# Second attention: preparation of its first batch five feed-forward steps sooner, on another PSUM bank

**Trace summary.** The page is one execution under the profiler, slowest core; times in us unless marked ns, Lnnn a source line. Parts: engine busy times, 40 slices in busy tenths (PEclk is TensorE's granted clock), DMA queues, the critical chain, the costliest instruction groups (busy, mean ns, idle before and its releaser), DMA issues. The chain is left out here.

```text
span 1574.7 us, 55380 instructions
## 1 busy us (share of the span) xinstructions
PE 1482.3 (94%) x17644; PEld 1136.0 (72%) x17644; DVE 1205.6 (77%) x3356; ACT 1045.4 (66%) x2564; POOL 974.8 (62%) x1161
## 2 busy tenths in 40 slices
PE   3899999999999899978999999999999999998998
PEld 2444444444444389967888889888888889897997
DVE  6787888888888568866778878787788878774666
ACT  0376777777777788855767777777777777774332
POOL 5355556565655157775787778777887778762222
PEclk8799999999999999987999999999999999999999
DMA  7444444444444200022222222222222222200121
GB/s 190 135 121 129 121 135 127 128 127 129 134 121 127 56 31 30 33 77 69 84 78 79 68 87 74 78 70 83 78 81 79 67 87 74 75 30 28 60 67 50
DMA packets 175163, 137.77 MB, mean 87 GB/s; under 512 B 13868, under 2 KB 144056, under 8 KB 175096
## 3 DMA queue, kind: packets, MB, share of 16 engines
q1 hardware_dynamic: 174128, 136.30, 30.1%
q10 hardware_dynamic: 968, 0.60, 0.1%
HBM read 68.95 MB, written 54.79 MB: 79 GB/s over the span
## 5 line engine op out<-in xcount | busy, mean ns | idle before, releaser
L918 DVE TENSOR_REDUCE shifts<-bank 128x2 bf16<-128x512 f32 x1024 | 690.5, 688 | 171.4 <-PE bank L1067 168.1
L865 ACT ACTIVATE probs<-bank 128x512 f32<-128x512 f32 x1024 | 577.0, 594 | 122.3 <-PE bank L1053 118.0
L1015 PE MATMUL bank<-values,probs 64*128 64x129 f32 x8192 | 579.8, 277 | 3.9 <-DVE o_even L885 0.7
L1015 PEld LDWEIGHTS bank<-values,probs 64*128 64x128 f32 x8192 | 526.9, 188 | 31.1 <-issue 11.0
L1053 PE MATMUL bank<-stack 49*128 49x256 bf16 x2048 | 366.2, 274 | 9.4 <-DMA stack<-shift_rows 6.1
L1067 PE MATMUL bank<-stack 48*128 48x256 bf16 x2048 | 364.6, 276 | 10.7 <-DVE shifts L918 5.8
L666 POOL TENSOR_TENSOR values<-mix,v_in 128x1024 f32<-128x1024 f32 x128 | 302.1, 2361 | 0.0
L675 POOL TENSOR_TENSOR o_odd<-o_odd,scaled 128x256 f32<-128x256 f32 x224 | 163.5, 730 | 162.5 <-ACT scaled L789 162.2
L1053 PEld LDWEIGHTS bank<-stack 49*128 49x128 bf16 x2048 | 165.7, 95 | 94.8 <-ACT probs L865 35.7
L789 ACT ACTIVATE scaled<-bank,recips 128x128 f32<-128x128 f32 x448 | 138.0, 358 | 88.5 <-DVE recips L912 88.5
L1067 PEld LDWEIGHTS bank<-stack 48*128 48x128 bf16 x2048 | 157.4, 96 | 34.3 <-DVE shifts L918 18.4
(11 more groups left out here) (169 smaller groups left out, 2158.8 us busy)
## 6 DMA issues: line engine op xcount, KB each, us to landing
stack<-score_parts SPq DMA_DIRECT2D x64, 512.0 KB, 3.9
stack<-score_parts SPq DMA_DIRECT2D x256, 96.0 KB
score_parts<-parts SPq DMA_DIRECT2D x256, 64.0 KB, 2.1
score_parts<-parts SPq DMA_DIRECT2D x128, 96.0 KB, 2.3
score_parts<-parts SPq DMA_DIRECT2D x64, 192.0 KB, 2.3
x_in_f<-x_all SPq DMA_DIRECT2D x64, 128.0 KB, 2.0
score_parts<-parts SPq DMA_DIRECT2D x64, 128.0 KB, 2.3
x_in<-in_L_attn_x SPq DMA_DIRECT2D x32, 128.0 KB, 3.6
```

The source lines that it names most:

```text
L865: act.activation(probs[:, s % RING, :, :].rearrange("p t n -> p (t n)"), s2[s % 2][:, :], ACT.Exp, scale=scale).then_inc(exp_done, 1)
L918: dve.tensor_reduce(shifts[:, :, hf, col], s1_bank(s)[:, :].rearrange("p (t n) -> p t n", t=TILES), op=ALU.max, axis=AX.X, negate=True).th ...
L1015: return pe.matmul(pv_bank(h)[:, q * (D + 1):(q + 1) * (D + 1)], probs[rows, h % RING, t, q * P:(q + 1) * P], values[b.odd][rows, t, h, :] ...
```

**Starting point.**

| | us |
|---|---|
| time before, median of 3 runs | 1577.44 (1575.67 to 1577.63) |
| profiled execution, time | 1577.22 |
| profiled execution, span of the trace | 1574.7 |
| busy PE / DVE / ACT / POOL in the span | 1482.3 / 1205.6 / 1045.4 / 974.8 |
| mean granted TensorE clock | 0.975 |
| first feed-forward, its product lines, about | 545 to 696 |
| second attention, first score | 698.31 |

**Computes.**

```python
x = _layernorm(x + L0_attn(x))     # 16 heads of 8, rotary embedding, softmax, output projection
x = _layernorm(x + L0_ffn(x))      # x W_fc (ternary), gelu, layernorm over 512, W_proj (ternary)
x = _layernorm(x + L1_attn(x))     # layernorm, q = k, softmax, mixing of heads by W_x, W_out
x = _layernorm(x + L1_ffn(x))      # gate and up (384), silu, down

# L1_attn
h = _layernorm(x, ln_g, ln_b)
kv = h @ W_kv
qk, v = jnp.split(kv, 2, axis=-1)                # heads of 8
scores = jnp.einsum('bhqd,bhkd->bhqk', qk, qk)
a1 = jax.nn.softmax(scores, axis=-1)
a1 = jnp.einsum('gh,bhqk->bgqk', W_x, a1)
o1 = jnp.einsum('bhij,bhjd->bhid', a1, v)
return o1.transpose(0, 2, 1, 3).reshape(b, n, dims) @ W_out
```

**Modification.** The loop of the first feed-forward ends four steps sooner, at step n-8 instead of n-4 (n is 32), and the eight steps left are written out. The second attention begins there: its steps -4 and -3 run ahead of step n-8, and its step -2 runs after step n-8 on every engine but SyncE, where it runs after step n-5. Before, steps -4 and -3 ran after step n-4, and step -2 after n-3 (on GpSimd ahead of n-3). Step -1 keeps its place, behind step n-1. The attention's small products move from bank 0 to bank 6, which the first feed-forward does not use, and one of its two banks for second scores moves from bank 6 to bank 0. The second feed-forward's banks 0 and 6 are swapped in the same way. TensorE's and SyncE's waits at the seam move or fall away with the order.

```diff
-    def loop(self, first=FIRST):
+    def loop(self, first=FIRST, left=4):
-        with self.eng.Fori(first // 2, (self.n - 4) // 2) as half:
+        with self.eng.Fori(first // 2, (self.n - left) // 2) as half:
...
-    xt_bank, out_bank = core.bank[2], core.bank[0]
-    up_banks = tuple(tuple(core.bank[k] for k in ks) for ks in ((3, 5, 6), (7, 1, 4)))
+    xt_bank, out_bank = core.bank[2], core.bank[6]
+    up_banks = tuple(tuple(core.bank[k] for k in ks) for ks in ((3, 5, 0), (7, 1, 4)))
...
-    ffn0_.loop(4)
-    ffn0_.at(n - 4)
+    ffn0_.loop(4, left=8)
 
     attn1.begin(kind, eng)
 
-    final("tensor", ffn0_, xt_ready=n)
     attn1.at(-4, -3)
-
-    final("sync", attn0, s_in_psum=n * HEADS, stacked0=n * 16, stacked1=n * 16)
-    if kind == "gpsimd":
+    ffn0_.at(n - 8)
+
+    if kind == "sync":
+        ffn0_.at(n - 7, n - 6, n - 5)
+        final("sync", attn0, s_in_psum=n * HEADS, stacked0=n * 16, stacked1=n * 16)
         attn1.at(-2)
-        ffn0_.at(n - 3)
     else:
-        ffn0_.at(n - 3)
         attn1.at(-2)
-    ffn0_.at(n - 2, n - 1)
+        ffn0_.at(n - 7, n - 6, n - 5)
+    ffn0_.at(n - 4, n - 3, n - 2, n - 1)
 
     final("tensor", ffn0_, h_ready=n * 2)
     attn1.at(-1)
...
-        attn1 = attention(nc, core, 1, (2, 3, 5, 6, 7, 1, 4, 0), by_slot, places[3], before=ffn0_)
+        attn1 = attention(nc, core, 1, (2, 3, 5, 0, 7, 1, 4, 6), by_slot, places[3], before=ffn0_)
```

More of the change, by code:

```diff
@@ L1670, in program @@
     n = core.n
-    assert n % 2 == 0 and n >= 8
+    assert n % 2 == 0 and n >= 12
     def final(on_kind, phase, **counts):
```

**Predicted.** TensorE was taken to bound the steady first feed-forward and the second attention, with nothing full at the seam; 1.8 + 2.0 + 1.7 - 1.0 = 4.5 us gave 1572.9 us, range 1569.0 to 1576.5.

**Outcome.** About level: a run takes 0.3% less time than it did.

| | before | after |
|---|---|---|
| time, median of 13 runs each | 1577.44 us (1575.56 to 1582.38) | 1572.34 us (1568.59 to 1578.32) |
| ratio to before, 95% interval | | 0.997 (0.9958 to 0.9982) |
| span of the profiled execution | 1574.7 us | 1571.1 us |

The kernel became faster by 5.1 us, between 2.8 and 6.6 us by the interval.

What follows compares the result with a forecast made beforehand.

Steps and rivals of the forecast that it cites:

- 1.8 us for the stack: First score of the second attention: of its 2.45 us wait for the stack, 1.8 us come back, GpSimd's earlier idle time limiting it.
- 2.0 us for the last product's wait: Final product of the first feed-forward: its 3.14 us wait for square sums shrinks to about 1.1 us, giving 2.0 us.
- 1.7 us for its clock: Last products of the first feed-forward: the clock, 0.76 there, holds once the gap is gone, giving 1.7 us with the rest.
- 1.0 us for crowding ScalarE in the full stretch: Steady first feed-forward: ScalarE, with 0.5 us to spare per step, gets some 3 us at once; charged 1.0 us.
- The way to slower: Full stretch: ScalarE's lateness opens a gap, the clock halves for about two steps, some 8 us lost, 1580 us; slower 0.09.

**Why the prediction was right, and where its steps were off.**

The forecast was 1572.9 us from four terms: 1.8 us for the stack, 2.0 us for the last product's wait, 1.7 us for its clock, less 1.0 us for crowding ScalarE in the full stretch. Measured were 1572.34 us.

**The main cause.** The transfers of batch 0's parts to DRAM and back no longer stand ahead of the first score. With every engine in the new order and only SyncE held back from those transfers until the last up projection, the kernel took 1577.87 us, ratio 1.0000 (0.9984 to 1.0016) to the kernel before; TensorE waited 5.55 us for the stack, and the first score stood at 147.9 us after the first up projection (148.2 us before the change, 142.3 us with it). So without the earlier transfers there is no gain. They are not all of it: of the 5.9 us by which the first score came nearer, 3.4 us are the earlier end of the last feed-forward product (from 145.7 to 142.4 us) and the rest is the wait of 2.45 us for the stack. No run started the transfers early and left the product as it was; from these rows the estimate is that this alone would bring no more than the 2.45 us.

**The last product's shorter wait and its held clock were counted as gains of their own.** Their sizes were nearly right: the wait fell from 3.14 to 1.40 us (1.74 us, forecast 2.0), and the rest of the product, from its first matmul to its last, from 3.98 to 2.37 us (1.61 us, forecast 1.7). But they were not independent of the stack. With GpSimd's order alone changed in the kernel before, the product waited only 1.72 us and kept its clock, and the kernel was slower, 1.0027 (1.0011 to 1.0042), as the first score then waited 7.78 us for the stack, whose transfers had started 0.5 us later and landed later still. These 3.4 us count only once the stack is out of the way. The sum held because one change freed both; the forecast had named the waits, but not which of them ended last.

**The stack's 1.8 us.** The forecast gave back 1.8 of the 2.45 us, as GpSimd had been idle only 1.78 us ahead of batch 1's parts. The first score got all of the 2.45 us. Of these, 1.5 us lasted until the first of step 0's second scores, which came 16.25 us after the first score before the change and 17.17 us with it. It waits for its shift rows, which go through SyncE behind batch 1's transfers, and GpSimd, now without idle time, began those parts 3.04 us after the first score (697.08 to 700.12 us) instead of 2.35 us (698.31 to 700.66 us). The size was about right, and so was the reason that not all comes back.

**The charge of 1.0 us in the full stretch did not come.** The step with the preparation took 6.31 us on TensorE (664.31 to 670.62 us) and the next one 4.13 us again. This is the step of the forecast that failed: ScalarE was late, as forecast (VectorE waited 3.18 us for its squares), but the square sums were still ready 0.3 us before TensorE wanted them. The slack held only with GpSimd's new order: in the changed kernel with GpSimd's old order put back, the product waited 1.21 us there.

**A gain that was not forecast.** In step 0 of the second attention, ScalarE can load its table for the exponentials only after its last feed-forward work. Timelines of VectorE, TensorE and ScalarE in the kernel before, and then in the changed one:

```profile
700.41 5.56 DVE L918 TENSOR_REDUCE shifts<-bank 128x2 bf16<-128x512 f32 x8 [0.98 <-PE bank L1067]
...
714.56 0.37 PE L1053 MATMUL bank<-stack 49*128 49x256 bf16 x1 [2.70 <-DMA stack<-shift_rows]
...
716.17 0.88 ACT L1387 ACTIVATE xh_all<-y_f,norm_shift_f,y_rstd_f 128x128 f32<-128x128 f32 x2 [3.77 <-POOL norm_shift_f L1352]
...
717.06 1.28 ACT L865 ACT_TABLE_LOAD   x1
...
719.01 0.39 PE L1053 MATMUL bank<-stack 49*128 49x256 bf16 x1 [1.91 <-ACT probs L865]
```

```profile
698.45 4.87 DVE L918 TENSOR_REDUCE shifts<-bank 128x2 bf16<-128x512 f32 x8
...
714.18 0.88 ACT L1387 ACTIVATE xh_all<-y_f,norm_shift_f,y_rstd_f 128x128 f32<-128x128 f32 x2 [2.33 <-POOL norm_shift_f L1352]
714.25 0.37 PE L1053 MATMUL bank<-stack 49*128 49x256 bf16 x1 [4.37 <-DMA stack<-shift_rows]
...
715.08 1.28 ACT L865 ACT_TABLE_LOAD   x1
...
717.03 0.39 PE L1053 MATMUL bank<-stack 49*128 49x256 bf16 x1 [0.24 <-ACT probs L865]
```

Before, step 0 had its stack first and then waited 1.91 us for the exponentials; now this wait is 0.24 us. The feed-forward's tail runs behind the sixteen maxima of step -1 on VectorE. These began 4.9 us earlier, counted from the first up projection, and took 12.1 us up to the tail (698.45 to 710.52 us) instead of 13.8 us (698.73 to 712.51 us). TensorE's first pairs of scores ran at full clock, 0.39 us a pair where a pair takes 0.61 us at the lower clock, and eight maxima in a row took 4.87 us instead of 5.56 us. How much of it is won varies: in the changed kernel with GpSimd's old order put back, where the first score had no wait either, step 0 still waited 0.93 us for the exponentials, and the whole seam had won 4.5 us instead of 7.1 us, 1.2 us of the difference being the product's wait in the full stretch.

**How near the number came is in part luck.** In the pair of traces the seam won 7.1 us, 2.6 us more than the forecast's 4.5 us: the charge did not come, and the gain in step 0 was not in the sum. The 13 runs have a median gain of 5.1 us, between 2.8 and 6.6 us by the interval, so the trace's seam lies above it. Why the median is lower than the seam of this trace is open; one trace of each kernel cannot show it.

**The way to slower did not open.** The forecast feared a gap in the full stretch that brings the clock down. No slice of the steady stretch shows a clock below 1.00.

The Trainium skill, "DMA: Bandwidth & Descriptors", section "Rules for kernel authors", advises to issue a transfer early and to wait for its semaphore late. The trace agrees: the first write goes out at 678.60 us, the last read of the stack is issued by 690.47 us, 11.9 us later, and the first score at 697.08 us does not wait.

**What to carry to other kernels.**

A wait may be worth nothing alone: where several waits follow each other at a seam, ask of each what would be waited for next if it vanished, and move first the chain that arrives last. A round trip through DRAM can be hidden behind the last full steps of the phase before, if a bank is free there. Work put into a full stretch must go behind, not ahead of, what that stretch's engines wait for, on the engine that is off the path too; here the old order on GpSimd cost a wait of 1.21 us.

**What the runs showed of the hardware.**

A round trip of six writes and eight reads, from the first write's issue to the first matmul on the data, took 10.6 us before the change, 10.3 us with the new banks alone, 10.85 us with the transfers held back and 12.4 us with GpSimd's order alone changed; SyncE alone spent 6.05 us on issuing the eight reads.

The granted clock kept 1.00 through TensorE's single gap of 1.40 us, and in the kernel before it was 0.76 in the slice that began inside the gap of 3.14 us. It was 0.50, the lower of its two levels, from 700 to 720 us in the kernel before, where TensorE does the first scores with waits of 0.2 to 2.7 us between them, and 0.62 and 0.50 in the changed kernel's two halves of that stretch.

ScalarE's switch to the exponential cost 1.28 us. The load began at 715.08 us, right behind the activation that ended at 715.06 us, and the exponential began at 716.38 us. The Trainium skill, "ScalarE: Activation LUTs", section "What ACT_TABLE_LOAD costs", gives about 1283 ns for the load, which agrees, and a drain of about 1380 ns besides, which this trace does not show; here the measurement decides.
